# Attention score rows filled by DMAs through scratch memory instead of by matmuls, in a three-stage decoder kernel

**Profiler page.** The page is one execution under the profiler, slowest core; times in us unless marked ns, Lnnn a source line. Parts: engine busy times, 40 slices in busy tenths (PEclk is TensorE's granted clock), DMA queues, the critical chain, the costliest instruction groups (busy, mean ns, idle before and its releaser), DMA issues. The chain is left out here.

```text
span 1463.4 us, 27314 instructions
## 1 busy us (share of the span) xinstructions
PE 1255.9 (86%) x9815; PEld 911.6 (62%) x9842; DVE 1118.1 (76%) x2739; ACT 842.4 (58%) x1619; POOL 509.0 (35%) x458
## 2 busy tenths in 40 slices
PE   5888888888888837888898888888866999999996
PEld 2555666666666625666666666666644777777774
DVE  1688777877778737887888888888856888878885
ACT  3677777767777425545555545555544555555554
POOL 3011111111111124766667666567542222222222
PEclk9999999999999657999999999999987999999998
DMA  1000000000000011000000000000001000000001
GB/s 31 10 9 9 9 17 9 9 9 9 16 10 2 2 41 60 15 15 15 15 15 15 19 21 20 15 15 15 1 0 49 8 15 15 8 15 15 15 8 22
DMA packets 55222, 22.75 MB, mean 16 GB/s; under 512 B 35888, under 2 KB 54064, under 8 KB 55088
## 3 DMA queue, kind: packets, MB, share of 16 engines
q1 hardware_dynamic: 55088, 21.01, 5.9%
HBM read 16.80 MB, written 4.19 MB: 14 GB/s over the span
## 5 line engine op out<-in xcount | busy, mean ns | idle before, releaser
L820 POOL TENSOR_TENSOR hl<-hg,hh 128x512 fp32r<-128x512 f32 x176 | 248.0, 1416 | 188.3 <-ACT hh L935 151.0
L935 ACT CAST hh<-hg 128x512 fp32r<-128x512 f32 x256 | 158.6, 620 | 221.4 <-DVE hg L1010 221.3
L1010 DVE SCALAR_TENSOR_TENSOR hg<-psH,gs 128x512 f32<-128x512 f32 x256 | 171.0, 684 | 58.9 <-PE psH L883 56.5
L1302 ACT ACTIVATE sg<-psgate 128x512 f32<-128x512 f32 x144 | 85.8, 596 | 146.1 <-PE psup L1252 146.1
L1353 DVE TENSOR_TENSOR tu<-sg,psup 128x512 f32<-128x512 f32 x128 | 87.9, 686 | 63.7 <-ACT sg L1302 63.7
L1029 DVE SCALAR_TENSOR_TENSOR wm<-ids,whl 128x512 fp32r<-128x512 int32 x128 | 136.4, 1067 | 0.0
L1228 POOL TENSOR_TENSOR hl<-hg,hh 128x512 fp32r<-128x512 f32 x48 | 62.0, 1293 | 202.7 <-ACT hh L1309 202.7
L272 POOL TENSOR_TENSOR rstd<-vare,minus_half 128x4 f32<-128x4 f32 x16 | 16.3, 1018 | 334.2 <-DVE vare L645 334.2
L881 PE MATMUL psH<-XTh,Wih 128*128 128x512 f32 x256 | 114.4, 447 | 20.1 <-DVE hg L1010 19.3
L406 PE MATMUL psP<-ident,PR 128*128 128x128 f32 x512 | 93.1, 310 | 42.6 <-ACT PR L504 42.6
L420 PEld LDWEIGHTS psO<-VB,PT 128*64 128x64 f32 x2048 | 77.3, 142 | 58.7 <-ACT PT L498 30.1
(11 more groups left out here) (215 smaller groups left out, 3250.4 us busy)
## 6 DMA issues: line engine op xcount, KB each, us to landing
xin<-in_x SPq DMA_DIRECT2D x32, 128.0 KB, 2.8
wts<-in_ctx SPq DMA_DIRECT2D x32, 128.0 KB, 3.0
ids<-in_itok_BxS2xS SPq DMA_DIRECT2D x32, 128.0 KB, 3.1
out<-x3s SPq DMA_DIRECT2D x32, 128.0 KB, 2.4
hg<-in_w_in SPq DMA_DIRECT2D x4, 256.0 KB, 4.2
hg<-in_w_out SPq DMA_DIRECT2D x4, 256.0 KB, 4.2
hg<-in_w_up SPq DMA_DIRECT2D x2, 192.0 KB, 3.0
hg<-in_w_down SPq DMA_DIRECT2D x2, 192.0 KB, 3.3
```

Source lines behind the costliest of these rows:

```text
L820: pool.tensor_tensor(hl[:, u % 4], hg[:, u % 4], hh[:, u % 4].bitcast(F32), ALU.subtract).then_inc(lo_made["gpsimd"], 1)
L935: act.copy(hh[:, u % 4], hg[:, u % 4]).then_inc(hi_made, 1)
L1010: stt(hg[:, u % 4], psH[u % 2][:], 0.0, gs[:, u // 2 % 2], ALU.max, ALU.mult).then_inc(gated, 1)
```

**Old kernel.**

| what | value |
|---|---|
| median of 3 runs | 1464.19 us (1455.93 to 1466.03) |
| profiled execution, its own time | 1465.24 us |
| its span in the trace | 1463.4 us |
| PE busy in the span | 1255.9 us (86%) |
| DVE, ACT, POOL busy | 1118.1 (76%), 842.4 (58%), 509.0 us (35%) |
| HBM read and written | 16.80 MB, 4.19 MB |

**Computes.**

```python
Q, K, V = proj(x, Wq, bq), proj(x, Wk, bk), proj(x, Wv, bv)     # (B, 16, 64, 8)
QK_s = einsum('bhld,bhsd->bhls', Q, K[:, :, sample_idx]) * scale
M = QK_s.max(-1) - QK_s.mean(-1)
top_idx = top_k(M, 25)                                          # rows that get real attention
out_red = softmax(Q[top_idx] @ K.T * scale) @ V
out = broadcast(V.mean(over rows)); out[top_idx] = out_red       # other rows get the mean of V
x = layernorm(x + out @ Wo + bo)
x = layernorm(x + gated_experts(x))                             # stage 2
x = layernorm(x + routed_experts(x))                            # stage 3
```

**Change tried.** The `rep` matmuls and their copies out of PSUM go. The sync engine stores the high and low parts of q and k of the chunk in preparation to scratch memory (four DMAs), and then 32 DMAs, each into eight partitions, write `QS` (16 x 32 KB) and `KS` (16 x 50 KB) from there. The value means are one matmul of 8 rows instead of eight broadcast ones; they are stored to scratch and two DMAs that repeat rows fill `att`. The columns of Wq and Wk are reordered within their heads on the host, so that rows of one DMA lie together.

```diff
 SLOTS = [
     ["A xT", "F mT", "A xS"],
     ["A q", "A k0"],
-    ["A v", "A k1"],
-    ["A sq0", "A sq1", "F sel"],
-    ["A sq2", "A sq3", "A sk00", "A sk01"],
-    ["F aT", "A sk10", "F y", "A sk11"],
-    ["A sk20", "A sk21", "A sk30"],
-    ["A vm", "A sk31", "F x1T"],
+    ["A k1", "A v"],
+    ["F sel", "A vm"],
+    [],
+    ["F aT", "F y"],
+    [],
+    ["F x1T"],
 ]
 ...
+            def spread_parts(c):
+
+                m, par = c + 1, (c + 1) % 2
+                wait(sp, q_spread, 256 * (m - 1))
+                wait(sp, k_spread, 256 * (m - 1))
+                sp.wait_ge(hi_made, 3 * m + 1)
+                sp.dma_start(k.q_parts[par, 0].rearrange("j r n -> (j r) n"), qhi[:].rearrange("p b l -> p (b l)")).then_inc(parts_stored, 16)
 ...
+                wait(sp, scored, UNITS * c)
+                sp.wait_ge(parts_stored, 64 * m + 64)
+                for j in range(4):
+                    for part in range(2):
+                        for copy in range(2):
+                            first = 32 * j + 2 * HD * part + HD * copy
+                            sp.dma_start(QS[first:first + HD, par].rearrange("p t b l -> p (t b l)"),
+                                         k.q_parts[par, part, j].rearrange("(d t) n -> d (t n)", t=4)
+                                         ).then_inc(q_spread, 16)
+                            first = 32 * j + 2 * HD * copy + HD * part
+                            sp.dma_start(KS[first:first + HD, par].rearrange("p t b l -> p (t b l)"),
+                                         k.k_parts[par, part, j].rearrange("(d t) n -> d (t n)", t=4)
+                                         ).then_inc(k_spread, 16)
+                b, n = spare_bank(c, "A vm")
+                sp.wait_ge(emptied[b], n)
+                sp.dma_start(k.vm_rows[par], vmean[:]).then_inc(vm_stored, 16)
 ...
+                for b2 in range(2):
+                    src = k.vm_rows[par].rearrange("(t b) d -> b t d", b=2)
+                    sp.dma_start(att[L * b2:L * b2 + L, par], src[b2].partition_broadcast(L)).then_inc(vm_spread, 16)
+
             load(0, 0)
             load(1, 1)
-            for pair in range((NCH - 2) // 2):
-
-                sp.wait_ge(xb_made, 2 * pair + 1)
-                load(2 * pair + 2, 0)
-                sp.wait_ge(xb_made, 2 * pair + 2)
-                load(2 * pair + 3, 1)
+            for c in range(-1, NCH - 1):
+                if c + 3 < NCH:
+                    sp.wait_ge(xb_made, c + 2)
+                    load(c + 3, (c + 3) % 2)
+                spread_parts(c)
 ...
                     if u == 0:
 
-                        if isinstance(c, int) and c == 0:
-                            for name in ("A sk30", "A sk31"):
-                                b, n = spare_bank(-1, name)
-                                pe.wait_ge(emptied[b], n)
-                        else:
-                            pe.wait_ge(probs, UNITS * c)
+                        pe.wait_ge(q_spread, 256 * (c + 1))
+                        pe.wait_ge(k_spread, 256 * (c + 1))
 ...
+                    dve.wait_ge(vm_spread, 32 * c)
                     mask = selT[:].bitcast(U32).rearrange("p (h a) -> p h a", a=1).to_broadcast([P, TC * H, HD])
 ...
```

More of the change, by code:

```diff
@@ L152, in attention @@
         selbd = sb("selbd", [P, 2, SELW])
-        rep = sb("rep", [P, 4, 4, P], F16)
         xin = sb("xin", [P, 2, TC, D])
@@ L157, in attention @@
         qhi, qlo = sb("qhi", [P, BC, L], F16), sb("qlo", [P, BC, L], F16)
-        khi, klo = sb("khi", [P, BC, KW], F16), sb("klo", [P, BC, KW], F16)
+        khi, klo = sb("khi", [P, BC, SW], F16), sb("klo", [P, BC, SW], F16)
         QS = sb("QS", [P, 2, 4, BC, L], F16)
@@ L162, in attention @@
         att = sb("att", [P, 2, TC, D])
+        vmean = sb("vmean", [BC, D])
         nmax, smax = sb("nmax", [P, 2, 8]), sb("smax", [P, 2, 8])
@@ L197, in attention @@
         hi_made = sem("high_parts_made")
+        parts_stored = sem("query_and_key_parts_stored")
+        q_spread, k_spread = sem("query_rows_spread"), sem("key_rows_spread")
+        vm_stored, vm_spread = sem("value_means_stored"), sem("value_means_spread")
         scored = sem("scores_filled")
@@ L233, in load @@
                     sp.dma_start(xin[L * b2:L * b2 + L, par], src[b2]).then_inc(x_loaded[par], 16)
+            def spread_parts(c):
[4 more added lines that the diff above has]
+                sp.dma_start(k.q_parts[par, 0].rearrange("j r n -> (j r) n"), qhi[:].rearrange("p b l -> p (b l)")).then_inc(parts_stored, 16)
+                b, n = spare_bank(c, "A q")
+                sp.wait_ge(emptied[b], n)
+                sp.dma_start(k.q_parts[par, 1].rearrange("j r n -> (j r) n"), qlo[:].rearrange("p b l -> p (b l)")).then_inc(parts_stored, 16)
+                sp.wait_ge(hi_made, 3 * m + 3)
+                sp.dma_start(k.k_parts[par, 0].rearrange("j r n -> (j r) n"), khi[:].rearrange("p b l -> p (b l)")).then_inc(parts_stored, 16)
+                for name in ("A k0", "A k1"):
+                    b, n = spare_bank(c, name)
+                    sp.wait_ge(emptied[b], n)
+                sp.dma_start(k.k_parts[par, 1].rearrange("j r n -> (j r) n"), klo[:].rearrange("p b l -> p (b l)")).then_inc(parts_stored, 16)
+                wait(sp, scored, UNITS * c)
[12 more added lines that the diff above has]
+                b, n = spare_bank(c, "A vm")
+                sp.wait_ge(emptied[b], n)
+                sp.dma_start(k.vm_rows[par], vmean[:]).then_inc(vm_stored, 16)
+                if c >= 1:
+                    b, n = spare_bank(c, "F aT")
+                    sp.wait_ge(filled[b], n)
+                sp.wait_ge(vm_stored, 16 * m + 16)
+                wait(sp, vm_spread, 32 * m)
+                for b2 in range(2):
+                    src = k.vm_rows[par].rearrange("(t b) d -> b t d", b=2)
+                    sp.dma_start(att[L * b2:L * b2 + L, par], src[b2].partition_broadcast(L)).then_inc(vm_spread, 16)
@@ L250, in _ @@
             pool.wait_ge(consts, 2)
-            pool.memset(rep[:], 0.0).then_inc(consts, 1)
             pool.memset(selbd[:], 0.0).then_inc(consts, 1)
@@ L255, in _ @@
             pool.memset(rstd[:], 0.0).then_inc(x1_kept, 1)
-            pool.wait_ge(consts, 6)
+            pool.wait_ge(consts, 5)
             for half in range(2):
                 pool.memset(VB[L * half:L * half + L, :, :, :, (HD + 1) * half + HD], 1.0).then_inc(consts, 1)
[L260 to L266, removed]
+                pool.wait_ge(consts, 6 + half)
             def body(c, par, scores, prepare, finish):
@@ L299, in _ @@
                       ).then_inc(bias_through, 1)
-            pe.wait_ge(consts, 24)
+            pe.wait_ge(consts, 7)
             pe.wait_ge(folded, FOLDED)
@@ L330, in item @@
                         h = int(name[-1])
-                        last = pe.matmul(bank[:, 0:4 * KW], Wk[:],
-                                         xT[:, 4 * h:4 * h + 4, :].rearrange("p b s -> p (b s)"),
+                        last = pe.matmul(bank[:, 0:4 * SW], Wk[:], xT[:, 4 * h:4 * h + 4, 0:SW],
                                          start=True, stop=True)
@@ L340, in item @@
                     elif name == "A vm":
[L341 to L357, removed]
+                        last = pe.matmul(bank[0:BC, 0:D], xT[:, :, KW - 1], Wv[:], start=True, stop=True)
                     elif name == "F mT":
@@ L461, in item @@
                     elif name == "A q":
+                        wait(act, parts_stored, 64 * (c + 1))
                         act.activation(qhi[:], bank[:].rearrange("p (b l) -> p b l", l=L), ACT.Identity,
@@ L465, in item @@
                         h = int(name[-1])
-                        act.activation(khi[:, 4 * h:4 * h + 4], bank[:, 0:4 * KW].rearrange("p (b s) -> p b s", s=KW),
+                        act.activation(khi[:, 4 * h:4 * h + 4], bank[:, 0:4 * SW].rearrange("p (b s) -> p b s", s=SW),
                                        ACT.Identity, bias=bkc[:, 0:1]).then_inc(hi_made, 1)
@@ L475, in item @@
                     elif name == "A vm":
[L477 to L484, removed]
+                        wait(act, vm_stored, 16 * (c + 1))
+                        act.copy(vmean[:], bank[0:BC, 0:D]).then_inc(emptied[b], 1)
                     elif name == "F aT":
@@ L522, in _ @@
             dve.wait_ge(loaded, 16 * 9)
-            dve.wait_ge(consts, 24)
+            dve.wait_ge(consts, 7)
             ts(Wqs[:], Wq[:], SCALE, None, ALU.mult).then_inc(folded, 1)
@@ L581, in low @@
                         h = int(name[-1])
-                        stt(klo[:, 4 * h:4 * h + 4], spare[b][:, 0:4 * KW].rearrange("p (b s) -> p b s", s=KW),
+                        stt(klo[:, 4 * h:4 * h + 4], spare[b][:, 0:4 * SW].rearrange("p (b s) -> p b s", s=SW),
                             bkc[:, 0:1], khi[:, 4 * h:4 * h + 4], ALU.add, ALU.subtract).then_inc(emptied[b], 1)
@@ L1403, in setup @@
     k = Kept()
```

(6 more changed lines are left out.)

**Predicted.** It bounded a body's saving by VectorE's 23 us and put the added spread on the path through the sync engine's order. 24 us of stall less 3 saved over 12 bodies: 1464 + 250 + some 10, 1725 us, range 1640 to 1800.

**After the run.** Slower: a run takes 27.9% more time than it did.

The changed kernel takes 1872.43 us (median of 4 runs, 1860.86 to 1876.21) against 1463.36 us: 1.279 times as long, 95% interval 1.272 to 1.287. The profiled span grew from 1463.4 to 1874.4 us, by 411. The attention stage ends 415 us later (the last `XTl` starts at 953.35 us instead of 537.85), so the whole loss lies in it; the two stages behind it took 4.5 us less than before.

A forecast was written before the change was run, and what follows sets the result against it.

The forecast's parts named there:

- this mechanism and its twelve bodies: Sync engine's queue, bodies 1 to 12: spread waits behind the load for `xb`, stalling the next first score; some 250 us lost.
- a stall of 24: Before the next body's first score: 24 us of stall taken, less 3 saved, in each of 12 bodies.
- about even: First two and last two bodies: no load is waited for, so the spread starts early and they come out about even.
- some 10 us: Last term of the sum 1464 + 250 + some 10, with no cause given in the sum.
- the issues set the pace: Spread: 32 issues at 0.47 us, 15 us, outlast the bytes' transfer of 5.5 us over 16 engines, 11 over eight.
- the forecast 1.25 and 3.9: Ahead of the spread: 1.25 us for two loads; four stores 1.9 us plus about 2 until the last lands.
- a stall of 26 us: Per body: 3.9 to the end of `xb`, 1.25 loads, stores 1.9 and 2, issues 15, last landing 2.
- the 17 to 22 of a faster issue: Stall in us if eight-row DMAs issue faster; the spread itself then still takes 6 to 11.
- 15 GB/s an engine: DMA rate for the spread's 1.34 MB, taken from 21.01 MB in 5.9% of 16 engines' span.
- less 3 saved: Attention body: spreading matmuls and copies removed save an estimated 3 us, at most about 7, down to VectorE's 23.
- the lower clock as a remark: TensorE may leave the long stalls at a lower clock, eating part of the saving; no size given.
- The rival: Spread lands in the body's tail, body falls to VectorE's 23 us: 16 times 6, about 1370 us; chance of faster 0.01.

**Why the prediction was right in direction and too small.**

The main cause of the loss of 409 us is the order of the sync engine's queue. In bodies 1 to 12 the stores and the spread stand behind a load that waits for `xb`, which GpSimd makes at the end of the body, so they begin only when nothing else is left to do, and TensorE idles 26 to 30 us before the next body's first score. With nothing changed but the load moved behind the spread, the kernel took 1548.8 instead of 1872.4 us, 324 of the 409 less. The prediction named this mechanism and its twelve bodies; both hold. It forecast 1725 us, 261 more than before, and 411 came in the span. Three terms of its sum were mis-sized. In the table, 3.9 us is the time by which a body's `xb` ended behind the next body's first score before the change.

| term | forecast | measured |
|---|---|---|
| from the end of `xb` to the next first score, 12 times | 20 us (a stall of 24, less these 3.9) | 25.3 us (mean) |
| from a body's first score to the end of `xb`, against 34.6 before | 3 less | 2.7 more (37.3, mean of the bodies behind these waits) |
| the bodies at the two ends of the stage | about even; the sum adds some 10 us without saying for what | 32 us in all |

The forecast is 12 x (20 + 3.9 - 3) + 10 = 261; measured, a body takes 62.6 us instead of 30.7, 12 x 31.9 = 383, plus 32 at the ends, 415 for the stage (the stages behind it took 4.5 us less). Of the 154 us between 261 and 415, the first term makes 64, the second 68 and the third 22.

1. The spread, which is the 32 DMAs that fill `QS` and `KS`. The step that failed was "the issues set the pace": 32 issues at 0.47 us, 15 us, the transfer of 1.34 MB taking 5.5 to 11 us under them. The issues took less, 0.34 us each and 10.9 us in all, and the transfer took more: 20.1 us from first issue to first score, at a DMA share of 0.41 to 0.47. The loads and stores ahead of it took 1.4 and 4.2 us, close to the forecast 1.25 and 3.9. (The prediction's own terms added up to a stall of 26 us; it then used 24, between this and the 17 to 22 of a faster issue.) The prediction had allowed for eight of the 16 engines, but took 15 GB/s an engine from the mean of the queue before the change. Here 1.34 MB in 20.1 us over about 7.1 busy engines (a share of 0.44) is 9.4 GB/s each. With the same bytes in DMAs of 16 rows, and the queue's order as it was, it took 12.5 us at a share of 0.78, 8.6 GB/s an engine, and the kernel 1772.5 us. While the rows of 4 and 6.4 KB move, the trace has eight under way at once for 85% of the time with DMAs of eight rows, and 16 for 58% with DMAs of 16. So the count of rows in a DMA decided how many engines worked, and each worked slower than had been assumed.

 The Trainium skill, page "DMA: Bandwidth & Descriptors", section on why a DMA increments its semaphore by 16, says that the DMA is spread over the largest number of engines, up to 16, that divides the slowest dimension of both sides. By it eight rows use eight engines. The trace agrees, with a share of 0.47 for eight rows and 0.87 for 16 while DMAs were being issued.

2. The body. The step that failed was "less 3 saved" with the lower clock as a remark: TensorE's order was cleared of its spreading matmuls and the body still became longer. The granted clock of a body fell from 0.94 to 0.59, and the rest of the chain (scores, transposes, weighing) runs on that clock: a group of 16 score matmuls takes 0.55 us at the lower level, 0.37 at the higher. It isn't the idle wait alone: with the load behind the spread and DMAs of 16 rows, where from the third chunk on no first score waits for a DMA, the clock was still 0.54 to 0.70, a body 35.4 us on average and the kernel 1533.9 us. It is the lost work: when 24 matmuls a body, whose results are overwritten, were put back into that kernel, the clock rose to 0.81 to 1.00, the mean body fell to 32.2 us and the kernel to 1496.7 us. So matmuls like the removed ones cost less time here than the clock that they keep up is worth. They are not free at every clock: a body with the 24 took 35.3 us at 0.81, one without them 34.4 at 0.70. And why bodies of the same work got 0.81 in one case and 1.00 in another stays open.

 The Trainium skill, page "TensorE: Matmul & The Clock Gate", part 1, says that the throttled state is the default and that activity releases it. The kernel with the 24 matmuls put back bears this out, with 0.81 to 1.00 in bodies of 385 to 388 matmuls against 0.54 to 0.70 in bodies of 362 to 366 without them.

3. The ends. The first chunk's spread was counted as about even with the matmuls it replaces. The first score came 12.6 us later (46.04 us instead of 33.48), since the 20 us of the spread have nothing to hide behind there; body 1's `xb` is 22.6 us late, and the part of the stage behind body 13 takes 9.5 us longer, at the low clock.

The rival, that the spread lands in the body's tail and the body falls to VectorE's 23 us, failed on its first half in the changed kernel. With the order mended the spread does hide, and the second half still fails. The shortest body with the order, the DMAs and the clock put right was 29.8 us, at full clock and with the 24 matmuls in it. That is no gain: at full clock a body of the kernel before took 29.6 us (us, busy of PE, PEld, DVE, ACT, POOL, then PEclk, DMA share, GB/s):

```profile
89.60:119.20 29.60, 25.75 (x398) 17.83 (x398) 23.75 (x72) 21.86 (x44) 4.33 (x5) 1.00 0.04 11
```

VectorE is busy 24 us in all of these bodies, so it is not what sets their length; that the chain from unit to unit does is argued and not shown. No run has a body at full clock without the 24 matmuls, so what their removal would save there is open.

**What to carry to other kernels.**

When transfers join an in-order queue, read from the trace when the waits ahead of them are satisfied: a wait that cost nothing as long as only an early load stood behind it holds everything that is put there. Count a DMA's rows before its bytes, since a DMA of few rows can leave engines idle, as the share of 0.47 with eight rows and 0.87 with 16 showed here. And before matmuls are taken off a TensorE that runs a chain of short dependent steps, see whether they stand in its gaps: they may be what holds its clock, and the path can then be longer without them, as it was here.

**What was not expected of the hardware.**

- A DMA's issue occupies the sync engine's queue by the shape: 0.29 us for eight rows, 0.42 for 16 rows, 0.43 for the 128-row constants at the start.
- DMAs of eight rows of 4 and 6.4 KB moved 9.4 GB/s for each busy engine, and those of 16 rows 8.6, below the 15 GB/s of the queue before.
- Extra matmuls with no use made a kernel faster: 1533.9 to 1496.7 us, with the granted clock of the whole run going from 0.829 to 0.918.
